# Second norm of an adaLN block: where GpSimd splits two weight parts, and who makes the four half rows

## What was changed

Three edits. GpSimd's low parts of pieces 1 and 2 of block 17 no longer follow the signal that the deviation is ready; they come after GpSimd's two low parts of `hT`, just ahead of piece 3. ScalarE makes two half rows of `xn` (the right halves) in place of one, and VectorE two (the left halves) in place of three. Of the matmuls whose result nobody reads, four of eight go ahead of the transposes, all three between them, and three of five behind them.

```diff
--- before.py
+++ after.py
@@ -61,7 +61,7 @@
 LOW_ORDER = (2, 0, 3, 1)
 
 
-WARM_ROWS, WARM_ROW, WARM_NORM, WARM_HALF, WARM_HIDDEN = 20, 3, 8, 3, 5
+WARM_ROWS, WARM_ROW, WARM_NORM, WARM_HIDDEN = 20, 3, 4, 2
 WARM_X, WARM_MOD, WARM_FOLD, WARM_LAST = 6, 2, 3, 1
 
 
@@ -593,9 +593,6 @@
                     pool.wait_ge(xbeta_ready, 1)
                     nc.gpsimd.tensor_tensor(x1[:, 0, :], t_row[:, 0, :], x_beta[:, 0, :], ALU.add).then_inc(xbeta_pool, 1)
                     split_low(PAIRS + 1, 0)
-                    pool.wait_ge(rstd_ready, 2)
-                    for piece in (1, 2):
-                        split_low(PAIRS + 1, piece)
                     return
                 m = nxt[0] + 1
                 for piece in range(3):
@@ -618,7 +615,8 @@
 
             for k in (2, 3):
                 hT_low(KT + k, k, slice(0, OWN))
-            split_low(PAIRS + 1, 3)
+            for piece in (1, 2, 3):
+                split_low(PAIRS + 1, piece)
 
             for g in range(HG):
                 m = PAIRS + g // 2 + 2
@@ -876,8 +874,9 @@
             row_std(1, OC)
             act.wait_ge(rstd_ready, 2)
 
-            nc.scalar.activation(xn[:, 0, HALVES[1]], x1[:, 0, HALVES[1]], ACT.Identity, bias=rs[:, 3, 0:1],
-                                 scale=rs[:, 2, 0:1]).then_inc(xn_ready, 1)
+            for c in range(OC):
+                nc.scalar.activation(xn[:, c, HALVES[1]], x1[:, c, HALVES[1]], ACT.Identity, bias=rs[:, 3, c:c + 1],
+                                     scale=rs[:, 2, c:c + 1]).then_inc(xn_ready, 1)
             for k in HIGH_ORDER:
                 hT_high(KT + k, k, 2 + k, 2, slice(0, OWN))
             fetch_table(ACT.Gelu)
@@ -1326,8 +1325,8 @@
                                             ALU.add).then_inc(modcol_ready, 1)
 
             row_rstd(link, mixed_row, OC, var_ready, std_ready, 2, rstd_ready, True)
-            for c, half in ((0, HALVES[0]), (1, HALVES[0]), (1, HALVES[1])):
-                nc.vector.tensor_scalar(xn[:, c, half], x1[:, c, half], mv[:, c, 0:1], rs[:, 2, c:c + 1], ALU.subtract,
+            for c in range(OC):
+                nc.vector.tensor_scalar(xn[:, c, HALVES[0]], x1[:, c, HALVES[0]], mv[:, c, 0:1], rs[:, 2, c:c + 1], ALU.subtract,
                                         ALU.mult).then_inc(xn_dve_ready, 1)
             second_columns()
             for k in range(KT):
@@ -1792,10 +1791,7 @@
                 if k < KT // 2:
                     pe.wait_ge(xn_dve_ready, 1 + OC)
                 else:
-                    if k == KT // 2:
-                        keep_warm(WARM_HALF, ps[1])
-                    pe.wait_ge(xn_ready, RC)
-                    pe.wait_ge(xn_dve_ready, 1 + OC + 1)
+                    pe.wait_ge(xn_ready, RC - 1 + OC)
                 for c in range(OC):
                     ins = nc.tensor.transpose(ps[2 + k][:, c * P:(c + 1) * P], xn[:, c, k * P:(k + 1) * P], ident[:])
                 ins.then_inc(xnT_psum, 1)
```

## What the kernel has to compute

```python
h = _layernorm(x) * (1 + ca) + sa
x = x + ga * attn(h, W_in, W_out, gamma, beta, D)       # the mixer
h = _layernorm(x) * (1 + cb) + sb                       # the second norm
h1 = gelu(einsum('lne,he->lnh', h, proj1) + proj1_bias) # hidden rows
x = x + gb * (einsum('lnh,eh->lne', h1, proj2) + proj2_bias)
```

## The kernel as it stood

| | |
|---|---|
| median of three runs | 268.26 us |
| profiled execution: its time / span of its slowest core | 269.6 us / 267.7 us |
| spans of the 8 cores | 265.2 to 267.7 us |
| granted TensorE clock, every core | 0.997 to 1.0 |
| busy: PE / VectorE / ScalarE / GpSimd | 259.0 / 204.2 / 150.4 / 174.3 us |
| share of PE in the chain that ended last | 84% |

### Profiler output for the unedited kernel

One profiled execution on the slowest core, in us unless ns is written; L12 is line 12 of the kernel. 1 busy time (PEld: TensorE's weight loads), 2 busy tenths in 40 slices (PEclk: granted clock), 3 DMA queues, 4 the chain that ended last, 5 costly groups with the idle time before them and its releaser, 6 DMA issues.

```text
span 267.7 us, 6195 instructions; the slowest of 8 cores (265.2 to 267.7 us)
## 1 busy us (share of the span) xinstructions
PE 259.0 (97%) x2108; PEld 234.7 (88%) x2108; DVE 204.2 (76%) x426; ACT 150.4 (56%) x328; POOL 174.3 (65%) x160
## 2 busy tenths in 40 slices
PE   6899999999999999999999999999999999999993
PEld 6777989899999989989989998998877799898882
DVE  5674467899789979979977898899887874454645
ACT  4425373946655944844744675494465367675640
POOL 8044398796896796696696589679653555454330
PEclk9999999999999999999999999999999999999999
DMA  6998499439428909707935540942520026666002
GB/s 152 247 330 285 82 203 235 183 87 209 180 61 225 339 8 265 245 2 202 307 121 183 115 179 11 271 153 81 157 82 0 0 82 271 207 192 186 11 4 84
DMA packets 15252, 41.75 MB, mean 156 GB/s; under 512 B 1840, under 2 KB 6128, under 8 KB 12912
## 3 DMA queue, kind: packets, MB, share of 16 engines
q1 hardware_dynamic: 15216, 41.30, 52.0%
HBM read 40.74 MB, written 0.56 MB: 154 GB/s over the span
## 4 chain that ended last, share of the span: by engine, by line
PE 84%; DVE 6%; DMA 3%; issue 3%; ACT 1%; SPq 1%; DVEq 0%; ACTq 0%
PE bank L1373 17%; PE bank L1375 15%; PE bank L1374 15%; DMA w_mod_sb<-w_mod_first_dram 3%; PE bank L1596 3%; PE bank L1574 3%; PE bank L1607 3%; PE bank L1860 2%; PE bank L1645 2%; PE bank L1641 2%; PE bank L1642 2%; PE bank L1857 2%; PE bank L1855 2%; PE bank L1380 2%; PE bank L1586 2%
## 5 line engine op out<-in xcount | busy, mean ns | idle before, releaser
L548 POOL TENSOR_TENSOR w_lo<-w_raw,w_hi 128x512 fp32r<-128x512 f32 x84 | 120.4, 1447 | 44.6 <-ACT w_hi L647 34.0
L1373 PE MATMUL bank<-hT_hi,w_hi 128*128 128x256 f32 x304 | 88.5, 291 | 0.1
L1374 PE MATMUL bank<-hT_lo,w_hi 128*128 128x256 f32 x304 | 85.9, 283 | 0.0
L1375 PE MATMUL bank<-hT_hi,w_lo 128*128 128x256 f32 x304 | 85.9, 283 | 0.0
L647 ACT CAST w_hi<-w_raw 128x512 fp32r<-128x512 f32 x96 | 59.0, 620 | 12.4 <-PE bank L1860 10.8
L1373 PEld LDWEIGHTS bank<-hT_hi,w_hi 128*128 128x128 f32 x304 | 58.1, 191 | 3.4 <-issue 1.4
L1374 PEld LDWEIGHTS bank<-hT_lo,w_hi 128*128 128x128 f32 x304 | 58.1, 191 | 0.6
L1375 PEld LDWEIGHTS bank<-hT_hi,w_lo 128*128 128x128 f32 x304 | 58.1, 191 | 0.0
L1100 DVE SCALAR_TENSOR_TENSOR wb_sum<-o_raw,col,wb_sum 128x512 f32<-128x512 f32 x16 | 25.2, 1576 | 0.0
L969 DVE TENSOR_TENSOR w_lo<-w_raw,w_hi 128x512 fp32r<-128x512 f32 x12 | 8.4, 704 | 16.7 <-ACT w_hi L647 16.7
L574 POOL TENSOR_TENSOR yy_sum<-yy_sum,y_sq 128x256 f32<-128x256 f32 x15 | 13.8, 921 | 10.7 <-ACT y_sq L759 10.7
(11 more groups left out here) (229 smaller groups left out, 556.6 us busy)
## 6 DMA issues: line engine op xcount, KB each, us to landing
w_raw<-w_blocks_dram SPq DMA_DIRECT2D x14, 1024.0 KB, 6.8
w_raw<-w_blocks_dram SPq DMA_DIRECT2D x16, 512.0 KB, 4.1
o_raw<-w_out_dram SPq DMA_DIRECT2D x16, 256.0 KB, 7.1
w_mod_sb<-w_mod_dram SPq DMA_DIRECT2D x4, 1024.0 KB, 11.0
w_mod_sb<-w_mod_first_dram SPq DMA_DIRECT2D x8, 256.0 KB, 8.6
w_raw<-w_blocks_dram SPq DMA_DIRECT2D x8, 256.0 KB, 10.2
e_hT<-cum_rows_scratch SPq DMA_DIRECT2D x16, 128.0 KB, 6.8
cum_b<-cum_rows_scratch SPq DMA_DIRECT2D x14, 128.0 KB, 7.4
```

The lines of the kernel that those rows point to most:

```text
L548: nc.gpsimd.tensor_tensor(w_lo[m % 2][:, part], w_raw[m % 2][:, part], w_hi[m % 2][:, part].bitcast(F32), ALU.subtract).then_inc(wlo_pool, 1)
L1373: nc.tensor.matmul(bank, lhsT=hi_l, rhs=hi_r, start=start, stop=False)
L1374: nc.tensor.matmul(bank, lhsT=hi_l, rhs=lo_r, start=False, stop=False)
L1375: return nc.tensor.matmul(bank, lhsT=lo_l, rhs=hi_r, start=False, stop=stop)
```

## A guess before measuring

Between deviation and first hidden group the chain was taken as TensorE throughout, a third of it unread matmuls. Ten fillers fewer save at most 2.24 us, less 0.4 us: net 1.8 us, so 266.5 us, range 265.6 to 267.7.

## Timing with the edit

The edit cost 0.79% of the run time.

The changed kernel takes 270.31 us (median of nine runs, 269.54 to 271.94) against 268.26 us before: ratio 1.0079, 95% interval 1.0059 to 1.0098. It is slower, where 266.5 us was forecast. Each time further on is read against the kernel before measured with it; in the first four experiments that kernel took 277.15 us, since TensorE was granted only 0.94 of its clock on four cores, averaged over a run, and mostly 0.97 to 1.00 on the other four, whatever the kernel.

A forecast was written before the change was run, and what follows sets the result against it.

The forecast's parts named there:

- The gain in the norm: VectorE's half rows in the norm: 0.99 us each beside GpSimd; without it two take at most 0.96 us.
- The sum of the norm: Deviation to first hidden group: ten fillers fewer save 2.24 us, ScalarE's exposed high parts take 0.4 back; net 1.8 us.
- The MLP behind it is back-to-back matmuls, so the gain should survive to the end: MLP after the norm: TensorE runs without gaps, so the 1.8 us net gain should reach the end.
- The loads of block 19 start some 5 us later, with slack: Weight loads behind the moved splits: block 19 starts some 5 us later, with slack; no cost was put on it.
- The way to the other side: First hidden groups: a TensorE gap drops its clock, 3.07 us becomes 6.1; 269.6 us. Slower by over 0.2%: 0.05.
- The moved splits cost GpSimd 2.65 us later: GpSimd after the norm: piece 2 ready near 220.2 us, needed by the fourth hidden group near 221, so just fits.

The follow-up runs named there:

- the first four experiments: Lower-clock runs against 277.15 us: changed kernel with block 19 early 275.46, splits back 276.43, modulation weights first 275.44; kernel before with block 19's first half late 277.78.

## Afterwards

### Why the prediction was wrong

**The main cause.** The weights of the MLP are double buffered: block 19 goes into the buffer of block 17, a half at a time, and each half is sent when ScalarE and GpSimd have split that half of block 17 into high and low parts. So the two moved splits are also what the load of block 19 waits for. Moved behind the norm, they send that load 3.9 us behind the first hidden matmul and not 3.0 us ahead of it, into the stretch in which 1 MB of modulation weights and block 20 are fetched as well. The first half of block 20 then takes 7.4 to 9.1 us to land, by core, where it took 4.1 to 5.7. ScalarE waits 2.3 to 5.3 us in all for weights, TensorE waits up to 1.6 us on `y_lo` (the low part of the hidden rows, which VectorE makes late, behind its own late split of weights), and on four of eight cores its clock then falls to half for 3.4 us.

Four kernels show it. With the two splits put back right behind the deviation, ahead of the half rows, and the rest of the change kept, the ratio to the kernel before is 0.9976 (interval 0.9958 to 0.9994). With the changed kernel's megabyte of modulation weights sent ahead of block 19, and nothing else touched, block 19 is sent as late as in the changed kernel, and the time is 266.70 us against 268.27 for the kernel before (ratio 0.9937, interval 0.9913 to 0.9961), where the changed kernel had 1.0079. With the changed kernel's block 19 loaded right after the mixer, into buffers that are free then, the ratio is 0.9948. With the kernel before left as it was but for both halves of block 19 sent late, it is 1.0166.

In all six kernels that ran at full clock, the wait on `y_lo` follows the landing of the first half of block 20, counted from the first hidden matmul: by 15.2 us no matmul waits over 0.2 us, at 15.6 to 16.2 us one waits 0.3 to 0.9 us, and from 16.5 us on 1.1 to 1.6 us; none of the 48 cores is an exception. In the changed kernel it lands at 15.9 to 17.7 us, in the kernel before at 11.9 to 13.6.

**The gain in the norm: right.** The prediction read VectorE's 0.99 us for a half row as GpSimd being in the way, and put two half rows without it at 0.96 us at most; they took 0.73. With the splits put back beside them, two took 1.68 us. The Trainium skill, in the page SBUF — State Buffer, section Who interferes with whom, says that a VectorE instruction with two inputs in SBUF contends with a GpSimd instruction that reads SBUF; the trace agrees with it for `w_lo`, which has two: 1.36 us on VectorE beside GpSimd and 0.69 us without.

**The sum of the norm: right.** 2.24 us fewer fillers (the matmuls whose result nobody reads) less 0.4 us for the first hidden groups made 1.8 us. Measured: 2.06 us less to the first hidden matmul, the 24 matmuls of the first hidden groups 3.58 us and not 3.07, so 0.5 us lost there, not all of which reached the end; with the megabyte sent early and the stall gone, the cores need about 1.9 us less from the first half row to the end (53.6 to 54.1 us against 55.4 to 56.1). How much of this 1.9 us the early megabyte adds by itself was not tried.

**"The MLP behind it is back-to-back matmuls, so the gain should survive to the end": this step failed.** Back-to-back matmuls say that data is in time, and nothing of how much slack it has. TensorE on the slowest core idled 1.8 us between 232 and 236 us, in the MLP, and lost about 1.7 us more at half clock: together more than the gain.

**"The loads of block 19 start some 5 us later, with slack": this is the term that was mis-sized.** The delay was seen, but not priced. Counted from the first hidden matmul, the first half moved by about 7 us, since the norm also grew shorter (3.0 us ahead of it before, 3.9 us behind it after). The second half moved by 3 us, and so did the megabyte of modulation weights, which stands behind it in SyncE's order and so came close ahead of block 20. The slack was taken from a quiet queue; in the crowd 512 KB took 6.7 us from issue to landing against 4.1 us (medians of five), and 1 MB 9.0 against 6.6. The Trainium skill, in the page DMA: Bandwidth & Descriptors, section Issuing engines are not separate DMA queues, says that all of a core's transfers run on the same 16 DMA engines; that moving one megabyte out of the stretch ended the stall agrees with it.

**The way to the other side: the wrong place.** Slower was foreseen as a gap in the norm that halves the clock in the first hidden groups, 269.6 us. The clock stayed full there (a granted clock of 1.00 from 212 to 232 us on the slowest core) with ten fillers fewer. It fell 22 us behind the first hidden matmul, after a wait for data. That the measured 270.31 us lies near the 269.6 us of this way is luck.

**"The moved splits cost GpSimd 2.65 us later" and still fit: right, as far as GpSimd's own time goes.** Six splits in a row took 8.73 us and slowed VectorE's `y_lo` beside them to 1.14 to 1.51 us; with the megabyte sent early the same `y_lo` still took 1.14 us, and that kernel was fast.

### What to carry to other kernels

Before moving work that frees a buffer, list what is waiting for the buffer: a split off the critical path still sets when the next load leaves, and a stage that grows shorter ahead of it takes the same slack a second time. Count the megabytes between the new issue time and the first use, not the landing time of one load in a quiet queue; one bulk load that nobody needs soon can be sent into an idle stretch of the DMA engines instead. A short stall of TensorE on one core can cost twice, by the wait and by the clock after it, and the slowest of eight cores is the time.

### What the runs showed of the hardware that was not expected

- The same stall does not always cost the clock. With both halves of block 19 late, TensorE of core 4 idled 2.3 us between 231 and 239 us and fell to half clock, while that of core 3 idled 2.6 us and stayed at full clock. In the changed kernel cores 0, 3, 4 and 6 (longest wait on `y_lo` 1.6 us) fell, and core 1 (1.5 us) did not. Each that fell stayed at half clock for 3.4 us. What else decides was not tried.
- On a chip that granted TensorE 0.82 to 0.88 of its clock in this stretch, with the first half of block 19 sent late, ScalarE waited up to 6.0 us for weights, but no matmul waited more than 0.6 us on `y_lo`. At full clock, with both halves late, 5.8 us of ScalarE's waiting went with a matmul's wait of 1.6 us. That a slower TensorE hides late data would fit, but the two kernels differ in the second half too, so it is not shown.
- VectorE's half row of 128x256 without GpSimd took 0.37 us (two in 0.73 us), against 0.99 us beside it: 2.7 times as long.
- One load of 512 KB, sent at the same point (8.6 us behind the first hidden matmul, core 4), landed after 8.8 us with 1.5 MB sent in the 2 us ahead of it, and after 4.7 us with the megabyte of modulation weights sent earlier.
